# Softmax of the first attention: exponentials head by head from the accumulator, with the row sum in the same instruction

**Profile.** One profiled execution on the slowest core, in us unless ns is written; L12 is line 12 of the kernel. 1 busy time (PEld: TensorE's weight loads), 2 busy tenths in 40 slices (PEclk: granted clock), 3 DMA queues, 4 the chain that ended last, 5 costly groups with the idle time before them and its releaser, 6 DMA issues.

```text
span 839.3 us, 21605 instructions
## 1 busy us (share of the span) xinstructions
PE 668.3 (80%) x8112; PEld 543.4 (65%) x8112; DVE 440.2 (52%) x1535; ACT 330.4 (39%) x653; POOL 283.8 (34%) x365
## 2 busy tenths in 40 slices
PE   3468796997799699689689779677817999999990
PEld 3336665865766676566576574465717999999990
DVE  3526368277377457636837736735362444444433
ACT  0024233244234225413424423421224777777760
POOL 2230032442541542343264254153532333234310
PEclk9579698798799699789789879957557999999996
DMA  7240010010010010001000000890003535541106
GB/s 248 80 138 1 2 30 2 2 30 2 17 29 0 0 41 2 0 15 29 0 15 0 0 15 4 227 301 22 17 15 123 188 99 195 177 150 47 47 20 182
DMA packets 30177, 52.69 MB, mean 63 GB/s; under 512 B 5310, under 2 KB 21284, under 8 KB 29750
## 3 DMA queue, kind: packets, MB, share of 16 engines
q1 hardware_dynamic: 23134, 40.55, 15.7%
q0 software_dynamic: 5376, 10.35, 3.8%
q10 hardware_dynamic: 1624, 1.20, 0.5%
HBM read 37.96 MB, written 14.13 MB: 62 GB/s over the span
## 4 chain that ended last, share of the span: by engine, by line
PE 59%; DVE 14%; POOL 9%; issue 6%; SPq 5%; DMA 3%; ACT 3%; POOLq 0%; DVEq 0%
PE slot L385 9%; PE slot L369 7%; PE slot L684 7%; PE slot L815 6%; PE slot L753 5%; SPq L652 5%; PE slot L374 4%; PE slot L677 4%; POOL lr L1171 3%; PE slot L757 3%; POOL ss L1171 3%; PE slot L856 3%; DVE pr L1376 2%; PE slot L729 2%; DVE nmax L1371 2%
## 5 line engine op out<-in xcount | busy, mean ns | idle before, releaser
L1164 POOL TENSOR_TENSOR rstd<-mv,neg_half 98x2 f32<-98x2 f32 x32 | 23.0, 719 | 226.3 <-DVE mv L1333 226.3
L702 PE MATMUL slot<-ident,pr 49*49 49x49 f32 x1536 | 61.1, 262 | 45.8 <-DVE pr L1393 39.9
L702 PEld LDWEIGHTS slot<-ident,pr 49*49 49x49 f32 x1536 | 59.1, 179 | 47.3 <-issue 47.1
L462 POOL DMA_INDIRECT expert_parts<-ye,token x40 | 40.1, 1002 | 121.2 <-DVE ye L550 113.5
L753 PE MATMUL slot<-ring,xnT 128*113 128x384 f32 x192 | 73.8, 507 | 8.1 <-DVE qk_affine L1317 8.1
L530 DVE COPY pT<-ring 128x1152 f32 x40 | 32.4, 810 | 64.1 <-PE slot L374 60.4
L369 PE MATMUL slot<-xeT,pT 128*128 128x128 f32 x480 | 63.4, 283 | 0.0
L1007 ACT ACTIVATE xnT<-slot 96x196 f32<-96x196 f32 (+1 forms) x64 | 19.7, 332 | 109.3 <-PE slot L718 62.5
L1022 ACT ACTIVATE ring<-slot 113x768 f32<-113x768 f32 x32 | 25.9, 811 | 91.9 <-PE slot L757 91.9
L369 PEld LDWEIGHTS slot<-xeT,pT 128*128 128x128 f32 x480 | 58.9, 195 | 2.4
L1541 DVE TENSOR_SCALAR fac<-slot 113x12 f32<-113x12 f32 x16 | 2.7, 171 | 95.7 <-PE slot L856 95.7
(11 more groups left out here) (206 smaller groups left out, 1562.6 us busy)
## 6 DMA issues: line engine op xcount, KB each, us to landing
ring<-in_w SPq DMA_DIRECT2D x16, 579.0 KB
ring<-in_w SPq DMA_DIRECT2D x16, 576.0 KB
expert_rows<-blank SPq DMA_DIRECT2D x16, 394.1 KB
x_in<-in_x SPq DMA_DIRECT2D x16, 294.0 KB, 2.7
xe<-expert_rows POOLq DMA_DIRECT2D x40, 97.0 KB, 3.1
ring<-expert_parts SPq DMA_DIRECT2D x8, 294.0 KB
ring<-in_w_moh SPq DMA_DIRECT2D x1, 1728.0 KB, 11.9
b<-in_b SPq DMA_DIRECT2D x1, 1536.0 KB, 6.9
```

The lines of the kernel that those rows point to most:

```text
L462: pool.indirect_dma_start(out=parts, out_offset=bass.IndirectOffsetOnAxis(ap=token[:, b, 0:1], axis=0), in_=ye[:, b, :], in_offset=None).t ...
L702: mm = pe.matmul(ps[r, b * BANK + n * N_TOK:b * BANK + (n + 1) * N_TOK], src[r, hf, c0:c0 + N_TOK], ident[r, 64 * i:64 * i + N_TOK], start ...
```

**Old kernel.**

| | before |
|---|---|
| time, median of 3 | 840.74 us |
| the profiled execution's own time | 840.97 us |
| its span | 839.3 us |
| PE busy | 668.3 us (80%) |
| VectorE (DVE) busy | 440.2 us (52%) |
| ScalarE (ACT) busy | 330.4 us (39%) |
| GpSimd (POOL) busy | 283.8 us (34%) |
| chain that ended last, by engine | PE 59%, DVE 14%, POOL 9%, ACT 3% |

**Computes.**

```python
q = _layernorm(q, q_norm_w, q_norm_b)
k = _layernorm(k, k_norm_w, k_norm_b)
attn = jax.nn.softmax(jnp.einsum('bhqd,bhkd->bhqk', q * scale, k), axis=-1)
o = jnp.einsum('bhqk,bhkd->bhqd', attn, v)
...
o = (masked_gates[..., None] * o).reshape(B, N, H * HD)
return o @ proj_w + proj_b
```

**Patch.** The subtraction of the maximum on VectorE and the one exponential over 588 columns are replaced by twelve exponentials of 49 columns that read the scores from PSUM, take the head's negated maximum as bias and collect the head's sum. The row sum on VectorE is left out, and the waits are renumbered. The second attention is as before.

```diff
@@ -1027,6 +1027,15 @@
                 x = buf[0:G, hf, 0:2 * HEADS]
                 act.activation(x, x, ACT.Exp).then_inc(S[done], 1)
 
+            def expo_by_head(hf, t1):
+
+                act.wait_ge(S["nm"], t1)
+                for n in range(H0):
+                    c0 = n // 6 * BANK + n % 6 * N_TOK
+                    m = act.activation(pr[0:G, hf, n * N_TOK:(n + 1) * N_TOK], PS[hf][0:G, c0:c0 + N_TOK], ACT.Exp,
+                                       bias=nmax[:, hf, n:n + 1], accum_out=fac[:, hf, n:n + 1])
+                m.then_inc(S["ex"], 1)
+
             def p_t(buf, s, ready, done, hf, t1):
                 copy(v3(buf[0:G, hf, 0:2 * HEADS], 2), banks(PS[s + hf], G, HEADS), ready, done, t1)
 
@@ -1090,10 +1099,10 @@
                 act.wait_ge(S["gsub"], i + 1)
                 act.activation(ge[:, :, :], gl[:, :, :], ACT.Exp).then_inc(S["gexp"], 1)
                 affine(b, kT, 2, "psum_kT", "kT")
-                expo(pr, "sub", "ex", *b[0])
+                expo_by_head(*b[0])
                 if C:
                     qk_t1(cp[:1])
-                expo(pr, "sub", "ex", *b[1])
+                expo_by_head(*b[1])
                 if C:
                     qk_t1(cp[1:])
                     expo(pr1, "sub1", "ex1", *cp[0])
@@ -1377,19 +1386,22 @@
                                            nm_buf[:, hf, 6 * b:6 * b + 6].unsqueeze(2).broadcast_to([G, 6, N_TOK]), ALU.add)
                 mm.then_inc(S[done], 1)
 
+            def head_max(hf, t1):
+                dve.wait_ge(S["psum_s"], t1)
+                per_head = banks(PS[hf], G, HEADS).rearrange("p b (h k) -> p b h k", h=6)
+                dve.tensor_reduce(v3(nmax[:, hf, :], 2), per_head, AX.X, ALU.max, negate=True).then_inc(S["nm"], 1)
+
             def weigh(i, hf, t1, between):
                 x = v3(pr[0:G, hf, 0:2 * HEADS], H0)
-                dve.wait_ge(S["ex"], t1)
-                dve.tensor_reduce(fac[:, hf, :], x, AX.X, ALU.add).then_inc(S["fac"], 1)
                 for n in between:
                     gate(i, n)
                 dve.wait_ge(S["gates"], i + 1)
-                dve.wait_ge(S["fac"], 3 * t1 - 2)
+                dve.wait_ge(S["ex"], t1)
                 dve.reciprocal(fac[:, hf, :], fac[:, hf, :]).then_inc(S["fac"], 1)
-                dve.wait_ge(S["fac"], 3 * t1 - 1)
+                dve.wait_ge(S["fac"], 2 * t1 - 1)
                 dve.tensor_tensor(v3(fac[:, hf, :], 2), v3(fac[:, hf, :], 2), gates[:, hf, :].rearrange("p (m b) -> p b m", b=2),
                                   ALU.mult).then_inc(S["fac"], 1)
-                dve.wait_ge(S["fac"], 3 * t1)
+                dve.wait_ge(S["fac"], 2 * t1)
                 dve.tensor_tensor(x, x, fac[:, hf, :].unsqueeze(2).broadcast_to([G, H0, N_TOK]), ALU.mult).then_inc(S["pn"], 1)
 
 
@@ -1637,7 +1649,8 @@
                 if C:
                     rotary(i - 1)
                 for n, (hf, t1) in enumerate(b):
-                    softmax_in(hf, t1, PS[hf], pr, nmax, "psum_s", "nm", "sub", between=(i, n))
+                    head_max(hf, t1)
+                    gate(i, n)
                 if C:
                     kv_mean(i - 1)
                     softmax_in(*cp[0], PS[2], pr1, nmax1, "psum_s1b", "nm1", "sub1", between=(i, 2))
```

**Forecast.** The path from first maximum to second attention's sums of squares was taken to bound each round, through ScalarE's copies. Copies 3.8 us later less row sums 0.67 + 0.69 gave +2.5 us, seven rounds +17: 858 us, range 844 to 876.

**Effect.** Change in run time: +2.4%.

The changed kernel took 860.62 us, the median of 4 runs (856.46 to 862.84), against 840.47 us for the kernel before (4 runs). The ratio is 1.0242 with a 95% interval of 1.0187 to 1.0298: slower by 20 us, clear of no change, though not of a loss just under 2%. The profiled execution took 862.65 us, with a span of 861.0 us.

What follows compares the result with a forecast made beforehand.

Steps and rivals of the forecast that it cites:

- What bounds the stretch: From first head maximum to second attention's sums of squares: TensorE waits for query and key copies, the last behind the second exponential.
- The price of a head: On ScalarE, each of twelve exponentials: 0.277 us from the Gelu less 0.20 for fewer columns, plus a guessed 0.08 for the collected sum.
- The copies: ScalarE's copies of the second attention's queries and keys: two sets at 3.4 us plus 1.4 us, minus 4.34, end 3.8 us later.
- What is given back: On VectorE, the two row sums leave the path: 0.67 + 0.69 us a round.
- Net +2.5 us a round: Per round with both attentions: copies 3.8 us later, less the two row sums; about +17 us in seven rounds.
- The sum: The forecast's total over seven rounds with both attentions, about +17 us; the first round gets about nothing.
- The strongest other side: On ScalarE, short activations follow at 0.10 us, twelve take 1.2 us, each round loses 1.9 us: 827 us; chance of faster 0.10.

**Why the prediction was right, and what it left out.**

Slower by 17 us to 858 us was forecast, and the changed kernel took 860.62 us against 840.47 us.

The main cause is the place of the second set of twelve exponentials in ScalarE's order. It takes 3.39 us where one exponential took 0.69 us, and TensorE waits for copies that ScalarE makes only behind it. With these two copies moved ahead of the second set, and nothing else changed, the kernel took 839.06 us: the loss was gone.

- **What bounds the stretch.** The prediction said that the second attention's scores wait for ScalarE's copies of its queries and keys, and that the second exponential stands ahead of the last of these. That held, as the run with the copies moved shows.
- **The price of a head.** It was put at 0.28 us: 0.20 for a small exponential with a bias, worked out from the Gelus of the experts, and a guess of 0.08 for the collected sum. Starts in the trace are about 0.28 us apart, 0.19 for the exponential and 0.09 for a separate instruction that reads the accumulator. That the guess came so near was luck; no row stood behind it. With the collected sum taken out, a set of twelve fell from 3.39 to 2.30 us. Without bias and from SBUF, twelve cut exponentials took 1.60 us, where one over all 588 columns takes 0.69 us.
- **The copies.** It was forecast that the last copy ends 3.8 us later; 8.29 us from the first maximum to the last copy stand against 4.34 us, 3.95 us later.
- **What is given back.** The two row sums that VectorE no longer takes, 1.36 us, were counted. From the last copy to the row sums of the second attention's squares the chain shrank by 1.18 us in one round and 1.55 us in another. Net +2.5 us a round was forecast; the stretch from the first maximum to these sums of squares, the softmax stretch, grew by 2.39 to 2.80 us in the seven rounds, 18.2 us together, where 17 us were forecast.
- **What was left out.** The sum stopped at the end of that stretch and took the rest of a round to be unchanged, without a reason. It was not: the six stretches from the sums of squares to the next maximum grew by 4.7 us together, unevenly, between -1.6 and +3.0 us each. In the third of these rounds the stretch took 54.34 us instead of 52.81 us with the same instructions on its chain, and three groups of matmuls took 7.45 us instead of 5.92 us, the whole difference. TensorE's granted clock over the first 18 us was 0.66 there instead of 0.81, that is, more of the time at 1.2 GHz and less at 2.4 GHz. The clock falls within the softmax stretch in both kernels (0.66 and 0.67 over that of this round), where TensorE is busy for about half of the time or less. The parts ahead of the first of these stretches and behind the last gave 1.2 us back, which leaves the 21.7 us of the two profiled spans. That the forecast came within 3 us of the time is thus in part luck.
- **The strongest other side.** The rival was that short exponentials follow each other at 0.10 us, with bias and sum hidden behind the one before, which would have given 827 us. Bias, source and read were not hidden (0.28 us a head); even without bias and read, from SBUF, the heads followed each other at 0.133 us.

A gain on the chain need not show in the time. In the kernel before, moving the copies ahead of the second exponential cut 6.1 us out of the seven softmax stretches, yet the kernel took 842.52 us, 1.0027 of the time before (0.9997 to 1.0057). In the profiled executions the stretches behind gave 5.4 us of it away, and the start of the program took 2.2 us more, which the move does not touch. TensorE's clock goes with the length of the stretches behind. In the second to fifth rounds of the kernel before, of the changed kernel and of the kernel before with the copies moved, the stretches behind of about 52.8 us had a granted clock of 0.80 to 0.82 over their first 18 us, and those of 53.98 to 54.37 us had 0.66 to 0.79. Why the clock rises early in one round and late in another was not settled; both lengths occur with a longer and with a shorter softmax alike.

The Trainium skill, "ScalarE: Activation LUTs", section "What ACT_TABLE_LOAD costs", gives 280 ns plus 0.833 ns a column for an activation with a bias column, 93 ns less where scale and bias are constants, and an overlap of about 93 ns between activations that follow each other. By it a head with bias is an estimated 0.23 us apart from the next and one without 0.13 us. The trace has 0.19 and 0.133 us: it agrees for the form without bias and from SBUF, and for the form with bias the measured 0.19 us stands. The Trainium skill, "Perfetto Trace Analysis", section "Optimizing Scalar/DVE Operations", puts ScalarE's data access at about 93 ns from SBUF and 51 ns from PSUM. If the 280 ns are for a source in SBUF, those 42 ns would bring the estimate for the form with bias, which reads PSUM here, to 0.185 us, in agreement with 0.19 us. No run here changed the source alone, so bias and source stay priced together.

**What to carry to other kernels.**

Work that moves from a busy engine to an idle one is priced by what stands behind it in the receiving engine's own order: ScalarE was 39% busy, and still 5.5 us more of it a round (two sets of 3.50 and 3.39 us for two exponentials of 0.69 us) landed ahead of the last of the copies that the next stage waited for. Count instructions rather than columns when a wide activation is cut up (here 0.69 us became 3.4 us, and 1.6 us by the cutting alone), and take the price from the starts of the nearest small activation. Then look whether something that others wait for can go first: here moving two copies was worth all of the loss, 839.06 us against 860.62 us.

**What was not expected of the hardware.**

- The collected sum of an activation is a second instruction on ScalarE, which adds 0.09 us to each head: a set of twelve took 3.39 us with it and 2.30 us without.
- The recorded duration of the small activations grows along a run of them, from 0.30 to 0.45 us over two sets, and the copy behind them is recorded with 0.61 us where 0.43 us is its usual time, while the starts stay equally far apart. Added means (192 x 0.370 = 71 us) thus overstate the 55.1 us in which the engine was busy with them.
- In the middle rounds of the kernels before and after, the stretch behind the softmax took about 52.8 or about 54.35 us, but for one of 53.98 us, with a granted TensorE clock of 0.80 to 0.82 or of 0.66 to 0.79 over its first 18 us; such steps of 1.5 us took back most of a gain of 6 us on the chain of the kernel before when its copies were moved.
